# Graph attention kernel: preparation moved into the first batch, stacks issued per part, another order of two products in the end part

**Profile.** The page is one execution under the profiler, slowest core; times in us unless marked ns, Lnnn a source line. Parts: engine busy times, 40 slices in busy tenths (PEclk is TensorE's granted clock), DMA queues, the critical chain, the costliest instruction groups (busy, mean ns, idle before and its releaser), DMA issues. The chain is left out here.

```text
span 847.6 us, 25356 instructions
## 1 busy us (share of the span) xinstructions
PE 819.3 (97%) x6984; PEld 677.7 (80%) x6984; DVE 740.3 (87%) x2371; ACT 716.8 (85%) x1717; POOL 636.2 (75%) x860
## 2 busy tenths in 40 slices
PE   7899999999999999999999999999999999999976
PEld 5577888787888888788887888888788888878655
DVE  5878898989989898998989989898998989899945
ACT  4898988979888898988989898898989889898933
POOL 3647687777878878787887878788787978878863
PEclk9999999999999999999999999999999999999998
DMA  7314242332414243342423324243332423333101
GB/s 227 96 44 101 63 101 83 89 97 78 102 60 113 68 108 81 93 102 62 112 74 102 84 90 102 68 106 80 96 90 84 102 74 100 86 90 95 41 1 50
DMA packets 60895, 74.13 MB, mean 87 GB/s; under 512 B 15936, under 2 KB 33984, under 8 KB 60864
## 3 DMA queue, kind: packets, MB, share of 16 engines
q1 hardware_dynamic: 55904, 68.73, 30.3%
q10 hardware_dynamic: 4704, 4.49, 2.0%
q0 software_dynamic: 256, 0.52, 0.3%
HBM read 14.94 MB, written 8.42 MB: 28 GB/s over the span
## 5 line engine op out<-in xcount | busy, mean ns | idle before, releaser
L1235 POOL TENSOR_SCALAR probs<-probs,rden 128x512 f32<-128x512 f32 x512 | 349.4, 697 | 132.1 <-DVE rden L910 129.8
L686 ACT ACTIVATE probs<-probs,row_min 128x512 f32<-128x512 f32 x512 | 371.6, 727 | 25.2 <-DVE row_min L904 24.8
L904 DVE CUSTOM_DVE_ANT_0 probs<-s_bank,mask 128x512 f32<-128x512 f32 x512 | 335.5, 684 | 40.1 <-PE s_bank L385 33.8
L392 PE MATMUL pt_bank<-ident,probs 128*128 128x128 f32 x2048 | 271.8, 274 | 6.0 <-ACT pt L693 2.2
L392 PEld LDWEIGHTS pt_bank<-ident,probs 128*128 128x128 f32 x2048 | 236.0, 141 | 37.6 <-issue 12.8
L385 PE MATMUL s_bank<-k_stack,q_stack 96*128 96x512 f32 x512 | 196.4, 443 | 4.8 <-DVE row_min L904 2.4
L693 ACT COPY pt<-pt_bank 128x512 f32<-128x512 f32 x256 | 148.9, 582 | 41.4 <-PE pt_bank L392 39.8
L408 PE MATMUL o_bank<-pt,v_cur 128*32 128x256 f32 x2048 | 123.8, 382 | 0.1
L385 PEld LDWEIGHTS s_bank<-k_stack,q_stack 96*128 96x128 f32 x512 | 90.5, 189 | 39.0 <-issue 17.9
L686 ACT ACTIVATION_READ_ACCUMULATOR probs<-probs,row_min 128x1 f32 x512 | 100.0, 195 | 0.0
L408 PEld LDWEIGHTS o_bank<-pt,v_cur 128*32 128x32 f32 x2048 | 60.2, 109 | 43.6 <-issue 10.8
(11 more groups left out here) (120 smaller groups left out, 1336.4 us busy)
## 6 DMA issues: line engine op xcount, KB each, us to landing
q_stack<-q_hi SPq DMA_DIRECT2D x252, 64.0 KB, 2.0
k_stack<-k_hi SPq DMA_DIRECT2D x248, 64.0 KB, 2.0
x_in<-in_x_dram SPq DMA_DIRECT2D x16, 512.0 KB, 3.5
q_stack<-q_lo SPq DMA_DIRECT2D x128, 64.0 KB, 2.0
k_stack<-k_lo SPq DMA_DIRECT2D x124, 64.0 KB, 2.0
out_dram<-z SPq DMA_DIRECT2D x15, 512.0 KB, 3.0
shift_rows<-shift_scratch ACTq DMA_DIRECT2D x15, 256.0 KB, 3.5
probs<-in_adj_dram SPq DMA_DIRECT2D x1, 1024.0 KB, 7.6
```

What stands on the lines that cost most here:

```text
L392: mm = nc.tensor.transpose(pt_bank[:, s, kt, :], probs[:, u % RING, s, kt * P:(kt + 1) * P], ident[:, :])
L686: nc.scalar.activation(p, p, ACT.Exp, bias=row_min[:, u % RING, s:s + 1], scale=-1.0, accum_out=den[:, u % RING, s:s + 1]).then_inc(exp_do ...
L904: nc.vector.tensor_tensor_reduce(probs[:, u % RING, s, :], s_bank[:, s, :], mask0[:, 2 * place(u)[1] + s, :], 1.0, TOP, ALU.add, ALU.min, ...
L1235: nc.gpsimd.tensor_scalar(p, p, rden[:, u % RING, s:s + 1], 1.0, ALU.mult, ALU.mult).then_inc(normed, 1)
```

**Timings so far.**

| what | value |
|---|---|
| time, median of 3 runs | 851.48 us (851.26 to 851.74) |
| the profiled execution's own time | 849.52 us |
| its span | 847.6 us |
| busy share of the span: PE, DVE, ACT, POOL | 97%, 87%, 85%, 75% |
| PE busy, from 20 to 25 us | 2.51 of 5 us |
| PE busy, from 80 to 130 us | 49.62 of 50 us |
| granted clock of PE, from 820 to 825 us | 0.93 |
| granted clock of PE, from 825 to 830 us | 0.50 |

**Reference program.**

```python
# layer 0, per graph: q, k, v = h @ W.T + b, 8 heads of 32
scores = jnp.einsum('bhqd,bhkd->bhqk', q, k) * scale
scores = jnp.where(adj == 0, -jnp.inf, scores)
out = softmax(scores) @ v, heads joined, @ Wo.T + bo
x = _layernorm(x + out)
# layer 1
h = x @ W                                   # 256 -> 128
e = leaky_relu(h @ a[0] + (h @ a[1]).T, 0.2) + NEG * (1.0 - adj)
x = _layernorm(x + concatenate([softmax(e) @ h, h]))
```

**Patch.** The start part loses the split of the output weights (`wo_high`, `wo_low`), the addition of the value bias and the second form of the mask (`edge`); the first three are put at steps of batch 0, and the last goes from DVE to POOL as four products of 512 columns, two each at steps 2 and 5. The sums of layer 1's weights are split: one part before the first low part of q, one part at step 9, the columns at steps 10 and 11. Stacks are issued as soon as one part of q or k is there. In the end part, `pv1(0)` is put ahead of the output projection, and DVE does the statistics of the older batch later.

```diff
 # SP
-            sp.wait_ge(qk_hi_done, 2)
-            sp.wait_ge(qk_lo_done, 2)
-            for head in range(G):
+            sp.wait_ge(qk_hi_done, 1)
+            for head in range(2):
+                stack_rows(sp, head, *Q_ROWS, (0,), stacked)
+            sp.wait_ge(qk_lo_done, 1)
+            for head in range(2):
+                stack_rows(sp, head, *Q_ROWS, (2,), stacked)
+            for head in range(2, G):
                 stack_rows(sp, head, *Q_ROWS, (0, 2), stacked)
 # PE
-            pe.wait_ge(w_lo_done, 4)
...
-                "pv1_half0": (1, 0), "wo_half1_tile0": (1, 3), "mask_t0": (1, 4), "wo_half1_tile1": (2, 0),
-                "x1_half0": (2, 4), "pv1_half1": (3, 3), "mask_t1": (4, 2), "x1_half1": (4, 4), "h": (5, 3),
-                "mask_t2": (6, 3), ...
+                "pv1_half0": (1, 0), "wo_half1_tile0": (1, 3), "mask_t0": (6, 4), "wo_half1_tile1": (2, 0),
+                "x1_half0": (2, 4), "pv1_half1": (3, 3), "mask_t1": (9, 4), "x1_half1": (4, 4), "h": (5, 3),
+                "mask_t2": (11, 4), ...
             def last_layer1(c):
                 pv(U // G - 1, c)
+                wait(pe, p1_done, 4 * c)
+                wait(pe, v_new_done, 2 * c + 2)
+                pv1(0, m1)
                 wait(pe, ot_lo_done, 4 * c + 4)
                 wait(pe, y_done, 2 * c + 1)
                 out_projection(1, 0)
                 out_projection(1, 1)
-                wait(pe, p1_done, 4 * c)
-                wait(pe, v_new_done, 2 * c + 2)
-                pv1(0, m1)
                 pv1(1, m2)
 # ACT
             for s in range(2):
                 exponential(0, 0, s)
-            act.wait_ge(w_turned, 4)
-            nc.scalar.copy(wo_hi[:, :, :].rearrange("p c d -> p (c d)"), wo_turned).then_inc(w_hi_done, 1)
...
+                "wo": (3, 4),
+                "mask_t0": (7, 2), "mask_t1": (10, 2), ..., "mask_t2": (12, 2), ...
 # DVE
             dve.wait_ge(consts_done, 1)
+            layer1_sums(0)          # waits for s_w1, the loads of W1 and a1
             qk_low(0, 0, q_lo, q_hi, 0, bias_q, m0)
             qk_low(0, 1, k_lo, k_hi, 0, bias_k, m1)
+            dve.wait_ge(s_adj, 16)
+            nc.vector.tensor_scalar(mask0[:, :, :], adj_in, 0, HUGE, ALU.is_equal, ALU.mult).then_inc(adj_read, 1)
             w_low(2, m2)
-            dve.wait_ge(s_adj, 16)
-            nc.vector.tensor_scalar(mask0[:, :, :], adj_in, 0, HUGE, ALU.is_equal, ALU.mult)
             qk_low(0, 2, q_lo, q_hi, 1, bias_q, m0)
             qk_low(0, 3, k_lo, k_hi, 1, bias_k, m1)
-            nc.vector.tensor_scalar(edge[:, :, :], adj_in, 0, -HUGE, ALU.is_equal, ALU.mult).then_inc(adj_read, 1)
...
-            dve.wait_ge(s_v_bias, 16)
-            v_add(0, 0, m2)
-            v_add(0, 1, m0)
-            dve.wait_ge(w_hi_done, 4)
-            nc.vector.tensor_tensor(wo_lo[...], wo_turned, wo_hi[...], ALU.subtract).then_inc(w_lo_done, 1)
...
             dve_place = {
+                "first_v0": (0, 4), "first_v1": (1, 4), "wo": (5, 3),
+                "sums1": (9, 2), "columns0": (10, 2), "columns1": (11, 2),
-                "aggr1": (4, 0), "left1": (4, 1), "w1": (4, 2), ...
+                "aggr1": (4, 0), "left1": (4, 1), ...
             def last_layer1(c):
                 ot_low(c, U // G - 1)
                 left_output(c - 1, 0, m1)
-                left_stats(c - 1, 0)
-                left_moments(c - 1, 0)
                 residual(c, 1)
                 row_stats(c, 1)
                 row_moments(c, 1)
                 left_output(c - 1, 1, m2)
+                left_stats(c - 1, 0)
+                left_moments(c - 1, 0)
                 left_stats(c - 1, 1)
 # POOL
+            def mask_rows(t):
+                if t == 0:
+                    wait_apart(pool, pool_passed, adj_read, 1)
+                    pool.wait_ge(w_turned, 3)
+                nc.gpsimd.tensor_scalar(edge[:, t, :], mask0[:, t, :], -1.0, 1.0, ALU.mult, ALU.mult
+                                        ).then_inc(mask_spread, 1)
             pool_place = {
+                "mask0": (2, 0), "mask1": (5, 0), "first_v": (3, 0),
```

More of the change, by code:

```diff
@@ L143, in gat_kernel @@
         x0_banks = [pt_bank[:, c, :, :].rearrange("p k q -> p (k q)") for c in range(C)]
-        wo_turned = x0_banks[0]
+        wo_turned = m1[:, :]
         tail_h = [s_bank[:, half, 0:2 * (F + O1)].rearrange("p (t o) -> p t o", t=2) for half in range(2)]
@@ L168, in gat_kernel @@
         adj_read = sem("adj_read")
+        mask_spread = sem("mask_spread")
         w1_steps = sem("w1_steps")
@@ L360, in three_products, with qk_tile @@
                 return nc.tensor.matmul(dst, lo_w, hi_x, start=False, stop=last)
-            def qk_tile(matrix, tile, bank):
+            def qk_tile(matrix, tile, bank, first=False):
                 cols = slice(tile * P, (tile + 1) * P)
                 for c in range(C):
+                    if first:
+                        pe.wait_ge(xt_lo_done, c + 1)
                     mm = three_products(bank[:, :], qkv_hi[:, matrix, c, cols], qkv_lo[:, matrix, c, cols],
@@ L449, in mask_transposed @@
                 if kt == 0:
-                    pe.wait_ge(adj_read, 1)
+                    pe.wait_ge(mask_spread, T)
                     pe.wait_ge(v_new_done, 1)
@@ L480, in _ @@
             w_transposed(1, m1)
-            pe.wait_ge(xt_lo_done, 2)
             pe.wait_ge(w_lo_done, 1)
-            qk_tile(0, 0, m0)
+            qk_tile(0, 0, m0, first=True)
             pe.wait_ge(w_lo_done, 2)
@@ L497, in _ @@
             pe.wait_ge(s_wo_rows, 16)
+            pe.wait_ge(qk_lo_done, 4)
             for c in range(C):
@@ L614, in beside @@
                             wait(pe, h_copied, 2 * c + 2)
+                        else:
+                            pe.wait_ge(w_lo_done, 4)
                         x_transposed(a, 1, m1)
@@ L762, in _ @@
             qk_hi(0, 0, q_hi, 0, bias_q, m0)
+            act.wait_ge(qk_hi_done, 1)
+            stack_rows(nc.scalar, 0, *Q_ROWS, (1,), stacked)
             qk_hi(0, 1, k_hi, 0, bias_k, m1)
             act.wait_ge(qk_hi_done, 2)
-            stack_rows(nc.scalar, 0, *Q_ROWS, (1,), stacked)
             stack_rows(nc.scalar, 0, *K_ROWS, (2,), stacked)
@@ L781, in _, with wo_high @@
                     exponential(g, g, s)
+            def wo_high():
+                act.wait_ge(w_turned, 4)
+                nc.scalar.copy(wo_hi[:, :, :].rearrange("p c d -> p (c d)"), wo_turned).then_inc(w_hi_done, 1)
             act_place = {
[2 rows of a table removed]
[3 rows of a table added]
                 "row_in": (9, 4), "k1": (11, 3), "exp0": (12, 4), "exp1": (14, 3), "mask_t3": (15, 3),
@@ L818, in beside @@
                 def beside(*at):
+                    if not has_prev and at == act_place["wo"]:
+                        wo_high()
                     if not has_prev and at == act_place["mask_t0"]:
@@ L1011, in w_low, with layer1_sums @@
                                                ALU.mult, ALU.subtract).then_inc(w_lo_done, 1)
+            def layer1_sums(part):
+                if part == 0:
+                    dve.wait_ge(s_w1, 16 * 2)
+                for k in range(C):
+                    nc.vector.tensor_tensor_reduce(a_prod, w1[:, k, F:F + O1], a_rows[:, part, :], 1.0, 0.0, ALU.mult,
+                                                   ALU.add, w1_a[:, part, k:k + 1]).then_inc(w1_steps, 1)
+                    dve.wait_ge(w1_steps, 2 * part + k + 1)
             w_low(0, m0)
@@ L1022, in _ @@
             dve.wait_ge(consts_done, 1)
+            layer1_sums(0)
             qk_low(0, 0, q_lo, q_hi, 0, bias_q, m0)
             qk_low(0, 1, k_lo, k_hi, 0, bias_k, m1)
+            dve.wait_ge(s_adj, 16)
+            nc.vector.tensor_scalar(mask0[:, :, :], adj_in, 0, HUGE, ALU.is_equal, ALU.mult).then_inc(adj_read, 1)
             w_low(2, m2)
-            dve.wait_ge(s_adj, 16)
-            nc.vector.tensor_scalar(mask0[:, :, :], adj_in, 0, HUGE, ALU.is_equal, ALU.mult)
             qk_low(0, 2, q_lo, q_hi, 1, bias_q, m0)
             qk_low(0, 3, k_lo, k_hi, 1, bias_k, m1)
-            nc.vector.tensor_scalar(edge[:, :, :], adj_in, 0, -HUGE, ALU.is_equal, ALU.mult).then_inc(adj_read, 1)
             nc.vector.memset(h[:, :, F + O1:F + O1 + 1], 1.0)
             dve.wait_ge(adj_read, 1)
-            for g in range(2):
-                for s in range(2):
-                    mask(g, g, s)
+            for s in range(2):
+                mask(0, 0, s)
+            mask(1, 1, 0)
             reciprocal(0, 0)
+            mask(1, 1, 1)
             for g in range(2, LEAD):
@@ L1039, in _, with wo_low, layer1_columns @@
                     mask(g, g, s)
-            dve.wait_ge(s_v_bias, 16)
-            v_add(0, 0, m2)
-            v_add(0, 1, m0)
-            dve.wait_ge(w_hi_done, 4)
[L1044 to L1060, removed]
+            def wo_low():
+                dve.wait_ge(w_hi_done, 4)
```

(39 more changed lines are left out.)

**After the run.** Run time went down by 0.84%.

| what | before | after |
|---|---|---|
| time, median of 4 runs | 851.61 us (851.26 to 852.16) | 844.56 us (842.59 to 845.35) |
| the profiled execution's own time | 849.52 us | 844.69 us |
| its span | 847.6 us | 842.8 us |
| from the last y of a first half to the end of the span | 811.81 to 847.6: 35.8 us | 812.02 to 842.8: 30.8 us |

The ratio is 0.9916, with a 95% interval of 0.9899 to 0.9932: 7.1 us faster, between 5.8 and 8.6. One thing is needed to read what follows: single executions of one kernel lie up to 5.7 us apart here (22 of the kernel before, on one chip, from 848.1 to 853.9 us), and the trace of before is from a short one, 2.1 us under its median. Two traces therefore show mechanisms; the medians and ratios show sizes. The ratio and its interval are the measure of a gain; the difference of two medians can lie up to 1 us from it.

What follows compares the result with a forecast made beforehand. The two ends decide; the batches between keep their code, with PE busy 49.62 of 50 us. From 851.48 us, minus 4.7 for the end and 0.3 for the start gives 846.5 us, range 843.3 to 849.9.

Steps and rivals of the forecast that it cites:

- The order of the end part: End part: pv1(0) run in PE's wait, statistics behind y; y three microseconds earlier, second half's transposes 2.75 us earlier.
- The clock: End part: without PE's long pause the granted clock stays full, saving 1.6 us, node transposes about 0.4 more.
- The 4.7 us for the end part as a whole: End part: earlier y and full clock together, minus 4.7 us, or minus 2.8 if the clock falls all the same.
- the term of the start part: Start part and batch 0: minus 0.3 us in all, with the first transposes about 0.6 us earlier.
- q's late low part: Start part: q_lo, behind sums waiting for W1's load, starts near 13.1, 2 us late, losing most of the gain there.
- the moved work: Batch 0: two bias additions, both weight splits and four mask products on POOL mostly fit into idle time.

**Why the prediction was right in its main step and too small in another.**

The main cause of the 7.1 us is the end part. With its edits alone the kernel took 846.1 us against 851.6, ratio 0.9939 (0.9917 to 0.996). What is called y here is the output projection with its input added, from which the layer norm forms x1, the input of layer 1; it is formed once per half batch, 32 times in all. Before, PE stood idle for 0.97 us until the low output part was there, then ran the last output projection and both products of the older batch's layer 1, 3.73 us. DVE, whose program has the older batch's division and statistics ahead of the last y, was idle for 3.58 us until the first of these products was there. So y came at 820.41, though the projection that it reads was over at 816.45, and the last half of layer 1 hung on that y. After, the first product runs ahead of the projection, partly in PE's idle time, the statistics stand behind y, and y starts 5.5 us behind the y before it instead of 8.6.

- The order of the end part was predicted from the rows, and came out in the trace: y at 817.4 (measured 817.51), the last transposes of x1 at 822.1 (821.97).
- The clock was said to stay up once the pause of 1.9 us was gone, and to be worth 2.0 us. In the trace it stays at 1.00, and the end part is 5.0 us shorter: 3.1 up to the last transposes, 1.9 behind them. A kernel with the old order and 14 idle transposes in that pause had the full clock too and an end part 2.1 us shorter in its trace. But its median was only 0.6 us under that of before (ratio 0.9994, 0.9978 to 1.001); the interval shuts out more than 1.9 us. So the mechanism is shown, and its worth in the mean of many runs is not; of the 2.0 us that the forecast gave it, the runs bear out 0.5 at best guess. The 4.7 us for the end part as a whole, against 5.2 by the ratio (3.4 to 7.1), holds.
- The step that failed is the term of the start part, "minus 0.3 us for the start in all": the first transposes 0.6 us earlier, the rest lost to q's late low part, and the moved work mostly in idle time of batch 0. With the start part's edits alone the kernel took 848.3 us against 851.6, ratio 0.9952 (0.9933 to 0.9971): 4.1 us, and at least 2.5, not 0.3. The weight split and bias additions moved into batch 0, alone, gave 2.0 us (849.2 us, ratio 0.9976, 0.9962 to 0.9991). In that trace the first transposes, which had waited for them, start 1.5 us earlier, and the granted clock does not fall near 25 us as it did before; 32 idle transposes there, which keep the clock up too, gave 1.4 us (ratio 0.9984, 0.9968 to 0.9999). The two causes were not parted.
- That q's low part, q_lo, would now wait on DVE for the load of W1 was read rightly (DVE idle for 2.16 us, q_lo 1.7 us later, first transposes 0.7 us earlier than before, where 0.6 was said), but whether it costs the kernel anything is not resolved: the start part with the wait and with layer 1's weights prepared in pieces took 848.3 us, the one without both 848.8. Preparing these weights in pieces, alone, gave nothing (852.6 against 851.75 us).
- Why 0.3 looked right: it was read from one trace whose execution took 849.5 us, 2.1 under its kernel's median, and in the pair of traces the changed kernel does lead by only 0.3 us at the 30th y. In the first trace PE's first products ran at the faster rate from 8.8 us on. In another execution with the same code up to there they were slow until 12.2, and the first scores came 1.8 us later. In the changed kernel q_lo waits for W1 until 12 us in any case, so a slow start might cost it less. That is argued from the rows, no run isolates it, and it cannot be the whole reason: without that wait the start part still took 848.8 us, and the moved weight split and bias additions 849.2.
- That the total came within 2 us of the forecast (844.56 against 846.5) is in part luck: the parts measured alone add up to more than the whole. Beside the end part alone only 1.6 us are left for the start (7.1 less 5.5).

What stays open: by the medians the two parts alone give 5.5 and 3.3 us, 8.8 together, and the change gave 7.1. The intervals allow this. The changed kernel, its start part alone, and its start part without the wait for W1 also lose 0.5 us in the last main batch (35.1 us from the 30th to the 31st y, 34.6 in the other eight traces): one small addition on DVE takes 0.63 to 0.65 us there instead of 0.16, for a reason that is open. As the start part alone loses it too, it does not explain why the parts do not add up. The earlier stacks and the mask moved to POOL were not run alone. How the end part's gain is shared between PE's and DVE's order is open too: PE's order alone showed 4.3 of 5.0 us in its trace, but its median was only 2.4 us under that of before, and DVE's order alone was not run.

**What to carry to other kernels.**

Where an engine waits in the last, serial part of a kernel, put older work whose inputs are ready into that wait, and nothing older ahead of the operation that the last stage hangs on: here that gave 5 us of 851. Work in front of a pipeline's first pass can cost most of its length, while inside the first batch it may find idle time: 2.5 us of such work on DVE and ACT (1.29, 0.68 and 0.56 us), moved so, gave 2.0, between 0.8 and 3.2, perhaps in part by the clock. Before a small term is read off one trace, see how far that execution lies from its kernel's median: here it lay 2.1 us below, more than the term.

**What the runs showed of the hardware.**

- In the end part of before, the granted clock fell from 1.00 (from 815 to 820 us) over 0.93 to 0.50 (from 825 to 830), where PE's longest single pause was 1.90 us and it had been busy for 2.01 of the 5 us from 820. With that pause filled by 14 transposes (1.69 us), busy for 3.90 of the 5 us, the clock stayed at 1.00. With only PE's order changed the longest pause was 1.11 us, PE was busy for 2.55 of the 5 us, and the clock stayed at 1.00 too.
- What a fall costs differs from execution to execution. One and the same end part took 35.8 us from the 31st y, the last but one, to the end of the span in the trace of before and 34.5 us in that of the start part without the wait for W1. Worked out from the granted clock of the 5 us stretches from 815 to 840, PE was at the lower clock for 6.8 us in the first and for 3.4 in the second.
- The first products of an execution run at about half the rate, for a time that differs from run to run. In one trace products of 512 columns took 0.39 us and started every 0.23 us from 8.8 us on; in another, with the same code up to there, they took 0.63 us and started every 0.43 us until about 12.2. The granted clock in the profile reads 1.00 from 5 to 15 us in both, so it does not show this; that it is the clock is argued from the rate. The Trainium skill, "TensorE: Matmul & The Clock Gate", section on the HAM clock gate, says that the throttled state is the default and that activity releases it. In the traces the times agree with that, 0.63 us going over to 0.39 us in an unbroken row of products, and the granted clock of 1.00 does not.
- A lead from the start part may shrink in the first batches, or stay. Against the first trace of before, the kernel with the moved weight split led by 1.9 us at the first y and by 0.9 at the fifth; the start part without the wait for W1 led by 1.6 and by 1.8.
- A small addition on DVE (128x4) took 0.16 us in the last main batch of eight traces and 0.63 to 0.65 us at the same place in the three with the rest of the changed start part.
